# A recommendation tower: one buffer of gathered rows in place of two, and table subtractions moved between one-hot columns

## What was changed

The two buffers `rows[q]` become one, `rows`: a gather group waits for the transposes of that group in the half just before, and the dense features of a half are loaded after the last transposes of the half before. Each pair's subtractions stand between the first two and the last two pieces of its one-hot columns (RING and CS are both 4, so before they stood behind all four). They read the high part from `table_hi` in SBUF; ScalarE's copies of it into PSUM (`upper_parts`) go away, and the PSUM tiles of the Gram products, which those copies had written first, are cleared by VectorE at the start. The pairs of the last chunk lie in `table_hi` in place of `rows[0]`.

```diff
-        rows = [sb(f"rows{n}", [P, (G + 1) * D]) for n in range(Q)]
+        rows = sb("rows", [P, (G + 1) * D])
...
-        last_pairs = rows[0][0:KR + 1, 0:KT * CHUNK].rearrange("r (t n) -> r t n", t=KT)
+        last_pairs = table_hi[0:KR + 1, 0, 0:KT * CHUNK].bitcast(fp32).rearrange("r (t n) -> r t n", t=KT)
...
-        two_psG = pb("psG", [P, 2, 512])
-        two_psM = pb("psM", [P, 2, 2, CHUNK])
...
+        psG = [pb(f"psG{i}", [P, 512]) for i in range(2)]
+        psM = [pb(f"psM{i}", [P, 2, CHUNK]) for i in range(2)]
...
                 for t, vs in enumerate(TGROUPS):
-                    if not (isinstance(m, int) and m == 0):
-
-                        pool.wait_ge(t_full, t_fill(m - 1, q, t) + 1)
+                    if not (isinstance(m, int) and m == 0 and q == 0):
+
+                        pool.wait_ge(t_full, t_fill(m, q, t) - NT + 1)
...
                             pool.indirect_dma_start(
-                                out=rows[q][:, v * D:(v + 1) * D], out_offset=None, in_=tables[GATHERED[v]],
+                                out=rows[:, v * D:(v + 1) * D], out_offset=None, in_=tables[GATHERED[v]],
...
                 sp.wait_ge(t_full, t_fill(m, q, NT - 1) + 1)
-                load_dense(m + 1, q)
+                load_dense(*((m, q + 1) if q + 1 < Q else (m + 1, 0)))
...
             def last_step(m, u):
+                sp.wait_ge(t_full, t_fill(m, 0, NT - 1) + 1)
+                load_dense(m, 1)
...
                 copy(table_hi[:, i, :], staged[i % STAGES][0:KP, :]).then_inc(hi_ready, 1)
-                act.wait_ge(hi_ready, i + 1)
-                if i >= 2:
-
-                    act.wait_ge(lo_ready, i - 1)
-                copy(upper_parts[i % 2][0:KP, :], table_hi[:, i, :].bitcast(fp32)).then_inc(upper_ready, 1)
...
-                dve.wait_ge(upper_ready, i + 1)
-                dve.tensor_tensor(table_lo[:, i, :], staged[i % STAGES][0:KP, :], upper_parts[i % 2][0:KP, :],
+                dve.wait_ge(hi_ready, i + 1)
+                dve.tensor_tensor(table_lo[:, i, :], staged[i % STAGES][0:KP, :], table_hi[:, i, :].bitcast(fp32),
                                   ALU.subtract).then_inc(lo_ready, 1)
...
+            for i in range(2):
+                clear = dve.memset(psG[i][:, :], 0.0)
+            clear.then_inc(products_clear, 1)
             dve.wait_ge(constants_ready, 2)
             for pair in range(NPAIRS):
-                onehots(0, pair, range(0, RING))
+
+                onehots(0, pair, range(0, CS // 2))
                 for i in range(2 * pair, min(2 * pair + 2, SMALL)):
                     split(i)
-                onehots(0, pair, range(RING, CS))
+                onehots(0, pair, range(CS // 2, CS))
...
-                    last = pe.transpose(psT[bank][:, v % 4 * P:(v % 4 + 1) * P], rows[q][:, v * D:(v + 1) * D], ident[:, :])
+                    last = pe.transpose(psT[bank][:, v % 4 * P:(v % 4 + 1) * P], rows[:, v * D:(v + 1) * D], ident[:, :])
```

More of the change, by code:

```diff
@@ L178, in dlrm_tower @@
         hi_ready = sem("hi_ready")
-        upper_ready = sem("upper_ready")
+        products_clear = sem("products_clear")
         lo_ready = sem("lo_ready")
@@ L300, in load_dense @@
                 at = m * CHUNK + q * P
-                sp.dma_start(rows[q][:, G * D:], dense[bass.ds(at, P), :]).then_inc(dense_ready[q], 16)
+                sp.dma_start(rows[:, G * D:], dense[bass.ds(at, P), :]).then_inc(dense_ready[q], 16)
             def load_wanted(m, pair):
@@ L425, in _ @@
                 if pair == 2:
-                    load_dense(0, 1)
                     for q in range(Q):
@@ L616, in last_step @@
             def last_step(m, u):
-                dve.wait_ge(t_full, t_fill(m, 0, NT - 1) + 1)
+                dve.wait_ge(small_full, small_fill(m, NPAIRS - 1) + 1)
                 dve.memset(last_pairs[:, 0, :], 1.0).then_inc(last_ones_ready, 1)
@@ L690, in products_of @@
                         if g == 0:
-                            pe.wait_ge(lo_ready, SMALL)
+                            pe.wait_ge(products_clear, 1)
                     else:
```

## The program it belongs to

```python
e = jnp.stack([tbl_f[ids[:, f]] for f in range(26)], axis=1)   # (2048, 26, 128)
sd = jnp.einsum('bfd,bd->bf', e, dense)
ss = jnp.einsum('bfd,bgd->bfg', e, e)
pairs = ss[:, iu, ju]                                          # upper triangle, 325
h = jnp.concatenate([dense, sd, pairs, dense], axis=1)
h = jnp.maximum(h @ W_top1 + b_top1, 0.0)
h = jnp.maximum(h @ W_top2 + b_top2, 0.0)
y = h @ W_top3
```

## Baseline

| what | value |
|---|---|
| median of 3 runs | 385.4 us (384.53 to 387.71) |
| the profiled execution | 389.39 us, span 387.6 us |
| PE busy | 339.3 us, 88% |
| PE weight loads busy | 306.1 us, 79% |
| POOL busy | 259.6 us, 67% |
| VectorE busy | 194.2 us, 50% |
| ScalarE busy | 193.7 us, 50% |
| gathers (POOL, L275) | 272, mean 950 ns, idle before them 83.6 us, of it 79.5 issue |
| one-hot columns (VectorE, L598) | 576, mean 384 ns |

### Its profile

How to read it: one execution, slowest core, us unless ns; L and a number is a source line. 1 busy time by engine, 2 the same in 40 slices (tenths; PEclk the granted TensorE clock), 3 DMA queues, 4 the chain that set the end, 5 groups by cost and what they waited for, 6 DMA issues and landing times.

```text
span 387.6 us, 14163 instructions
## 1 busy us (share of the span) xinstructions
PE 339.3 (88%) x6056; PEld 306.1 (79%) x6056; DVE 194.2 (50%) x589; ACT 193.7 (50%) x235; POOL 259.6 (67%) x280
## 2 busy tenths in 40 slices
PE   0456689799899998999899999999999999898767
PEld 0456678799788887989788998889888999787656
DVE  1678689559811785248713873196416852002000
ACT  1687425476614664366615664456355554534211
POOL 6777777777777777777777777777777777730000
PEclk9988699899989999999999999999999999999888
DMA  5999857445672258525542456245533552242120
GB/s 136 241 229 244 175 127 170 98 101 140 127 130 69 75 134 137 112 69 143 137 119 71 114 146 138 71 102 145 137 76 80 130 125 64 65 87 50 29 39 2
DMA packets 58562, 44.43 MB, mean 115 GB/s; under 512 B 37123, under 2 KB 52419, under 8 KB 58504
## 3 DMA queue, kind: packets, MB, share of 16 engines
q1 hardware_dynamic: 48172, 25.46, 31.3%
q0 software_dynamic: 8704, 17.84, 17.4%
q10 hardware_dynamic: 1628, 0.26, 0.4%
HBM read 37.78 MB, written 5.76 MB: 112 GB/s over the span
## 4 chain that ended last, share of the span: by engine, by line
PE 61%; DMA 17%; SPq 9%; issue 5%; ACT 4%; DVE 2%; ACTq 1%; POOL 1%
PE psL L649 26%; PE psM L730 10%; PE psG L700 8%; DMA pairs<-products 7%; DMA products<-gram 7%; PE psM L737 6%; PE psT L672 5%; SPq L226 4%; SPq L241 4%; PE psM L726 4%; DMA rows<-in_tbl,index 2%; ACT vec L452 2%; PE psM L742 1%; ACT gram L452 1%; DVE onehot L598 1%
## 5 line engine op out<-in xcount | busy, mean ns | idle before, releaser
L275 POOL DMA_INDIRECT rows<-in_tbl,index x272 | 258.5, 950 | 83.6 <-issue 79.5
L598 DVE TENSOR_SCALAR onehot<-wanted,row_of 125x256 fp32r<-125x256 int32 x576 | 180.8, 384 | 136.8 <-PE psL L649 128.0
L649 PE MATMUL psL<-onehot,table_hi 125*128 125x256 f32 x576 | 154.2, 303 | 12.7 <-issue 7.1
L649 PE MATMUL psL<-onehot,table_lo 125*128 125x256 f32 x576 | 146.5, 290 | 0.0
L649 PEld LDWEIGHTS psL<-onehot,table_hi 125*128 125x128 f32 x576 | 114.6, 199 | 15.6 <-issue 7.4
L649 PEld LDWEIGHTS psL<-onehot,table_lo 125*128 125x128 f32 x576 | 114.6, 199 | 0.4 <-issue 0.4
L452 ACT ACTIVATE vec<-psT 128x512 f32<-128x512 f32 (+1 forms) x78 | 87.7, 1124 | 41.2 <-PE psT L672 41.1
L452 ACT ACTIVATE vec<-psL 128x512 f32<-128x512 f32 (+1 forms) x40 | 44.4, 1109 | 46.9 <-PE psL L649 45.2
L700 PEld LDWEIGHTS psG<-vec 128*27 128x27 f32 x4096 | 46.0, 104 | 23.3 <-issue 18.2
L700 PE MATMUL psG<-vec 128*27 128x26 f32 x4096 | 55.1, 192 | 7.4 <-issue 5.6
L672 PE MATMUL psT<-ident,rows 128*128 128x128 f32 x288 | 45.2, 274 | 15.0 <-DMA rows<-in_tbl,index 15.0
(11 more groups left out here) (28 smaller groups left out, 74.9 us busy)
## 6 DMA issues: line engine op xcount, KB each, us to landing
wanted<-in_small_ids SPq DMA_DIRECT2D x32, 256.0 KB, 6.6
rows<-in_tbl,index POOLq DMA_INDIRECT x272, 2.5
products<-gram SPq DMA_DIRECT2D x24, 175.5 KB
vec<-in_tbl SPq DMA_DIRECT2D x6, 448.0 KB
pairs<-products SPq DMA_DIRECT2D x18, 104.0 KB
products<-gram SPq DMA_DIRECT2D x14, 87.8 KB
rows<-in_r_dense_features SPq DMA_DIRECT2D x16, 64.0 KB
wanted<-in_small_ids SPq DMA_DIRECT2D x8, 128.0 KB
```

Of the source, the lines that this page charges most:

```text
L275: pool.indirect_dma_start(out=rows[q][:, v * D:(v + 1) * D], out_offset=None, in_=tables[GATHERED[v]], in_offset=bass.IndirectOffsetOnAxis ...
L598: last = dve.tensor_scalar(onehot[:, c % RING, k, f, :], wanted[0:KP, slot, f, :], row_of[0:KP, o:o + 1], None, ALU.is_equal)
L649: last = pe.matmul(psL[bank][:, f * CHUNK:(f + 1) * CHUNK], part[:, 2 * pair + f, o * D:(o + 1) * D], onehot[:, c % RING, k, f, :], start= ...
```

## Forecast, written ahead of the run

TensorE was taken to bound the main loop, with POOL ahead. The profiled 389.4 us plus 6.0 of POOL delay less 6.3 of slack gave 389.1; with the median run 4 us shorter, 387.0 us was chosen, range 381.0 to 392.0.

## On the chip

New time over old: 1.0128, so slower.

| | median | runs |
|---|---|---|
| kernel before | 386.55 us | 384.53 to 388.72 |
| changed kernel | 391.61 us | 388.75 to 393.20 |
| ratio | 1.0128 | 95% interval 1.0077 to 1.0178 |

The change made the kernel slower by 1.3%.

A forecast was written before the change was run, and what follows sets the result against it.

The forecast's parts named there:

- a prologue that saves 9 us: Prologue, favourable case: if it saves 9 us, or the slack is larger, the end comes near 382 us.
- its way to 392: Strongest way to slower: POOL starts 10.5 us late, 4.2 beyond the slack, ending near 392; slower by over 1% had 0.30.
- a prologue that saves only 2 us: Prologue, unfavourable case: tables land late or two SBUF operands slow the subtractions, so only 2 us are saved.
- 6.0 us of delay in POOL: Chunk 1's first gather: waits 12.5 us longer for transposes, less 6.5 us from the shorter prologue; POOL stops about 6.0 us.
- 6.3 us of slack: Late in the loop: chunk 7's first group lands near 307.8 and is transposed at 314.05, leaving 6.3 us.
- That POOL never makes up a delay: Gather stream through the main loop: at 1.25 us a gather, POOL never makes up the stop of about 6.0 us.
- The saving of the prologue: Prologue: half the one-hot columns overlap with look-ups, cutting VectorE's 9.5 us a pair to about 7.8, some 6.5 over four pairs.
- two SBUF operands: Prologue subtractions: reading two operands from SBUF might slow them, one reason the prologue might save only 2 us.
- The landing forecast for chunk 7's first group: Late in the loop: issued from 300.3 us, four gathers and 2.5 us to land, so rows land near 307.8.

## Review

### Why the forecast time was near and its reasons only partly right

**The main cause.** POOL's stream of 272 gathers, one each 1.25 us without a break, has no room to make up a delay, and once the prologue is short its lateness reaches the end of the kernel almost whole. The change makes that stream some 3.6 us late (last gather at 346.4 in place of 342.8 us). In the trace of the changed kernel about 3.2 us come from three gathers of the prologue that take 1.56, 2.49 and 1.96 us in place of 0.94 where VectorE subtracts with both operands in SBUF; 0.6 us come from the wait of the single buffer. The changed kernel took 391.61 us against 386.55 (ratio 1.0128, interval 1.0077 to 1.0178), and on another chip 1.0101 of the kernel before, so it was some 5 and 4 us slower. Moving the subtractions alone, with their second operand in PSUM and two buffers, gave 0.9981; the changed kernel with two buffers gave 1.0081, a step of 3.9 us that goes with the stretched gathers. That lateness costs time by itself was shown both ways: POOL held back by 3.0 us, with nothing else added to the moved subtractions, raised 0.9981 to 1.0054, and with three gathers left out, on another chip, the 1.0081 of the two buffers fell to 0.9993 and the 0.9981 of the moved subtractions to 0.9898. These last two kernels are 3.7 us apart while their last gathers are 1.7 us apart, so a further cost of the subtractions from SBUF, of about 2 us, is not excluded.

**The time.** 387.0 us was forecast, between 381 and 392, and most likely within 1% of before. The measured 391.61 is at the upper end of the range, and the ratio is just over 1%, an outcome that had been given 0.30. That the number came so near is in part luck. For a prologue that saves 9 us the forecast named 382, and 9.4 us were saved; its way to 392 was a prologue that saves only 2 us. Its sum was the 389.4 us of the profiled execution, plus 6.0 us of delay in POOL, less 6.3 us of slack; with the 3.9 us of delay that came about it gives 387.0, or 2.4 us less than the kernel before, where the medians rose by 5.1. A delay put too long hid part of a slack put too large.

**That POOL never makes up a delay: right.** The gathers run at 1.25 us to the end in every trace, and the lateness at chunk 1's first gather, 3.9 us, is still 3.6 us at the last.

**The saving of the prologue: right in kind, too small.** 6.5 us were summed from VectorE's rows (the 9.5 and 7.8 us a pair that were read there make 6.8 over four pairs). The first transposes of chunk 0's second half moved from 57.15 to 47.79 us, 9.4 us. The last pair has only one table and gained more than the others: its subtraction started at 51.54 before and at 41.09 after.

**Where POOL's delay comes from: wrong.** The forecast had POOL stop for 6.0 us at chunk 1's first gather, 12.5 us for the missing buffer less 6.5 for the prologue. That wait was 0.6 us more than the usual issue, as transposes came earlier than forecast and the gathers came later. The stretched gathers were in no term of the sum: two SBUF operands were weighed as something that might slow the subtractions, and these kept their pace (two in 2.35 to 2.40 us; one took 1.21 from PSUM). POOL paid instead. The same stretch in the two kernels, in their timelines; first the changed kernel, where a gather beside the subtractions of pair 2 takes 1.96 us:

```profile
27.49 2.40 DVE L568 TENSOR_TENSOR table_lo<-vec,table_hi 125x1024 fp32r<-125x1024 f32 x2
...
28.75 1.96 POOL L271 DMA_INDIRECT rows<-in_tbl,index  x1 [0.30 <-issue]
```

and the kernel with the order alone, its subtractions from PSUM at the same moment:

```profile
27.49 1.21 DVE L576 TENSOR_TENSOR table_lo<-vec,psG 125x1024 fp32r<-125x1024 f32 x1
28.62 1.21 DVE L576 TENSOR_TENSOR table_lo<-vec,psM 125x1024 fp32r<-125x1024 f32 x1
...
28.23 0.94 POOL L275 DMA_INDIRECT rows<-in_tbl,index  x1 [0.30 <-issue]
```

The kernel before shows it too, at its one VectorE operation on two SBUF operands, the sum for the first dense layer's weights; the gather beside it is the longest of that trace:

```profile
52.67 0.69 DVE L610 TENSOR_TENSOR w1d<-vec 128x512 f32<-128x512 f32 x1
...
52.75 1.42 POOL L275 DMA_INDIRECT rows<-in_tbl,index  x1 [0.30 <-issue]
```

**The slack: wrong, and the largest error.** 6.3 us were read from one group late in the loop with 2.5 us from issue to landing. If that slack were there in the usual execution, the 9.4 us shorter prologue should have won about 6 us with two buffers and the subtractions from PSUM; it won 0.2%, an interval from 2.5 us faster to 1.0 us slower. With three gathers left out as well the ratio was 0.9898, so POOL's pace withheld some 3.2 us of the gain; of the 9.4 us only 3.9 show even then, and where the rest went is open (in that trace TensorE waits only 1 us for rows behind the prologue). Two readings went wrong. The landing is not always 2.5 us: in the kernel before the first group's took 8.3 us, in the changed kernel it was 6.0 us in chunk 1, beside the stores and loads of a chunk's products, and the longest on the chain that ended last was 9.3 us. (The landing forecast for chunk 7's first group, 307.8, counts four steps of 1.25 us where three lie between the first and the last gather, and starts 1.0 us early; the two nearly cancel.) And the trace came from an execution of 389.39 us, above the median, whose later transposes had more slack than usual. How much of the error belongs to each was not separated.

**What the late stream does to TensorE.** In the trace of the changed kernel TensorE waits 7.0 us for rows behind the prologue; in the kernel before it did not wait at all there. The second half of chunk 1 alone, first to last transposes, took 21.2 us (79.78 to 101.02) where it took 13.0 before (89.54 to 102.56), and with it went 8.2 us of TensorE's lead. In the first half of chunk 2 the lead grew again from 1.5 to 5.2 us (the second half's first transposes at 128.03 against 133.27), and by chunk 7 it was down to 1.1.

**The single buffer's own share.** With the new order it cost 0.6 us of waiting at chunk 1, and the changed kernel with one buffer (1.0128 and 1.0101) and with two (1.0081, interval 1.0050 to 1.0112) are not told apart. With the old order the single buffer alone cost 3.8% (402.01 us), since with the slow prologue POOL then stood for 14.7 us in three waits, and one gather took 4.66 us. So the two parts of the change hang together: the new order is what makes one buffer bearable. A stretch of one gather to 8.53 us, in a kernel with one buffer and subtractions from PSUM, remains unexplained.

### What to carry to other kernels

An engine whose idle time is nearly all issue can have nothing to spare: POOL showed 67% and had no gap to catch up in, so count its start-to-start time (272 times 1.25 us = 340 us) against the span before trusting the engine that seems to bind. When an operand moves from PSUM to SBUF, look at what the other engine with gathers in flight is doing at that moment, not only at the instruction that reads it. Read slack from the landing beside the heaviest traffic and from more than one execution, and test it by holding the stream back for a known time.

### What the runs showed of the hardware

A gather that starts while a VectorE operation on two SBUF operands runs ends 0.8 us after the end of that operation, or of the next when two follow each other: 13.11 after 12.30, 23.44 after 22.62 and 30.71 after 29.89 in the changed kernel, 54.17 after 53.36 in the kernel before. In the changed kernel gathers that started before such an operation, or within 0.02 us of its start, took 0.94 to 0.99 us (the one at 13.41 beside a subtraction from 13.47 on took 0.94).

TensorE's longest wait for rows cost more than itself. The windows of the changed kernel around it (window us, length, busy us and instructions of TensorE, its weight loads, VectorE, ScalarE and POOL, then granted TensorE clock, DMA share, GB/s):

```profile
87.00:91.00 4.00, 3.67 (x85) 3.08 (x84) 2.99 (x12) 1.49 (x2) 3.09 (x4) 1.00 0.39 85
91.00:95.00 4.00, 0.00 (x0) 0.00 (x0) 1.29 (x5) 0.91 (x1) 3.08 (x4) 0.90 0.88 179
95.00:98.00 3.00, 2.51 (x70) 2.13 (x71) 0.00 (x0) 1.36 (x2) 2.29 (x3) 0.50 1.03 128
98.00:102.00 4.00, 4.00 (x25) 4.00 (x24) 1.92 (x7) 1.26 (x3) 2.88 (x4) 0.63 0.50 125
```

TensorE ran no matmul from 91 to 95 us. When it goes on, the granted clock is 0.50, the level of 1.2 GHz, and it rises within the window from 98 to 102; matmuls of the look-ups then take 0.41 us in place of 0.28. The chain has 16 of these matmuls at 3.66 us there, and about 2.07 us in most of the rest of the loop.

Subtractions of 1024 columns ran at the same pace from PSUM and SBUF (1.21 us each, and 2.35 to 2.40 for two); the cost of the second operand in SBUF appeared on POOL.
